# Two experts' weights scaled as a group of their own and used first, with the first segment's low halves on GpSimd

## The edit

The experts fall into two groups, the first two and the other six, each with scales of its own. Only the first group's gate and up pieces are reduced ahead of the first gate, with one product chain for both; the other reductions, spreads and scales stand in a list by unit (MAXIMA, SPREADS). In the first segment h goes to a ring of four buffers in SBUF and its low half is made by GpSimd, which also splits some experts' weights. The down sum of that segment is taken out twice, once for each group; for later segments h is scaled so that one factor fits both groups. Products of ones are issued ahead of the first gate (WARM). The attention weights are prepared from unit 32 on, not from unit 16.

```diff
+    MAXIMA = [(0, "w_scale", 1), (0, "w_max", (0, 2)), (1, "w_max", (0, 3)), (2, "w_max", (1, 1)), (3, "w_max", (1, 2)),
+              (4, "w_max", (1, 3)), (4, "w_diag", 2), (5, "w_scale", 2),
+              (7, "w_max", (2, 1)), (8, "w_max", (2, 2)), (9, "w_max", (2, 3)), (9, "w_diag", 3), (10, "w_scale", 3),
+              (14, "h_scales", 0)]
+    WARM = (22, 4, 9)
+    SPREADS = [(0, 1), (7, 2), (12, 3)]
+    LATE = {("d", 0): 1, ("d", 1): 5, ("g", 2): 6, ("u", 2): 6, ("g", 3): 7, ("u", 3): 8, ("d", 2): 11}
+    VECTOR_LOW = {(w, x): SL * x + v for w, v in (("g", -5), ("u", -4), ("d", 1)) for x in range(4 - (w == "d"), X)}
+    VECTOR_LOW.update({("d", 0): 2, ("g", 2): 6, ("u", 2): 6, ("d", 2): 11})
...
-    for x in range(1, X):
-        for w, lead in (("g", -1), ("u", 0), ("d", 5)):
-            act_at[SL * (x - 1) + lead].append(("w" + w + "_hi", x))
-            t = SL * (x - 1) + lead + 1
-            load[t] += SPARE
-            dve_at[t].append(("w" + w + "_lo", x))
...
+    load.update({t: -(T + 64) for t in range(NC)})
+    for x in range(X):
+        for w, lead in (("g", -6), ("u", -5), ("d", 0)):
+            t = LATE.get((w, x), max(SL * x + lead, 0))
+            if x or w == "d":
+                act_at[t].append(("w" + w + "_hi", x))
+                if (w, x) in VECTOR_LOW:
+                    dve_at[VECTOR_LOW[w, x]].append(("w" + w + "_lo", x))
+                    load[VECTOR_LOW[w, x]] += SPARE
+                else:
+                    pool_at[t].append(("w" + w + "_lo", x))
+    for t, kind, i in MAXIMA:
+        dve_at[t].append((kind, i))
+        load[t] += SPARE
+    for t, i in SPREADS:
+        held[t - 1] = held[t] = ("spread", i)
+        pe_at[t].append(("spread", i))
...
+        if s == 0:
+            take(NU_A + LAG + 1, "out_T", 0, "resid")
+        t = take(NC * (s + 1) + LAG + 1, "out_T", s + 1, "resid")
...
-    t = NC // 2
+    t = NC
...
-        later[n + LAG] = n + LAG + (n % NC == 0)
+        later[n + LAG] = n + LAG + (n % NC == 0 or n == NU_A)
...
+        NHF = 4
+        def h_sb(n):
+            return arena[:, 3 * n_raw + n % NHF * T:3 * n_raw + (n % NHF + 1) * T]
...
+        G, U, DN, Q, K, V = (0, 2), (1, 3), (4, 5), 6, 7, 8
...
+        def group(n):
+            return int(n % NC >= NU_A)
...
+        SPREAD = [(0, 2), (4, 1), (2, 2), (5, 1)]
...
+            for w in range(3):
+                load_w(w, 0)
+            for w in range(3):
+                for i in range(1, NP):
+                    load_w(w, i)
...
-                pe.matmul(misc_ps[:, 0:P], ones[:, :], max_diag[:, :], start=True, stop=True).then_inc(sem("spread"), 1)
+                for j in range(SPREAD[i][1]):
+                    made = pe.matmul(misc_ps[:, cols(j, P)], ones[:, :], max_diag[:, j, :], start=True, stop=True)
+                made.then_inc(sem("spread"), 1)
...
-                    pe.wait_ge(sem("h_lo"), n - NUP + 1)
+                    pe.wait_ge(low_of("u", c // SL), low_count("u", c // SL))
+                if n >= NC + NUP:
+                    pe.wait_ge(sem("h_lo"), n - NUP - NC + 1)
+                elif n >= NUP:
+                    pe.wait_ge(sem("h"), n - NUP + 1)
...
-                pe.wait_ge(sem("h_lo"), n + 1)
+                pe.wait_ge(sem("h_lo"), n - NC + 1) if n >= NC else pe.wait_ge(sem("h_lo_first"), n + 1)
                 if s == 0 and c % SL == 0:
-                    pe.wait_ge(sem("wd_lo"), c // SL + 1)
-                if c == 0 and s:
-                    pe.wait_ge(sem("down_evac"), s)
-                pe.matmul(down_ps[:, :], wd_lo[:, cols(c, P)], h_hi[:, i, :], start=c == 0, stop=False)
+                    pe.wait_ge(low_of("d", c // SL), low_count("d", c // SL))
+                if n == NU_A or c == 0 and s:
+                    pe.wait_ge(sem("down_evac"), s + 1)
+                first, last = c == 0 or n == NU_A, c == NC - 1 or n == NU_A - 1
+                pe.matmul(down_ps[:, :], wd_lo[:, cols(c, P)], h_hi[:, i, :], start=first, stop=False)
                 pe.matmul(down_ps[:, :], wd_hi[:, cols(c, P)], h_hi[:, i, :], start=False, stop=False)
-                pe.matmul(down_ps[:, :], wd_hi[:, cols(c, P)], h_lo[:, i, :], start=False, stop=c == NC - 1
+                pe.matmul(down_ps[:, :], wd_hi[:, cols(c, P)], h_lo[:, i, :], start=False, stop=last
...
+            def idle(k):
+                for _ in range(k):
+                    pe.matmul(gate_ps[0][:, 0:P], ones[:, :], ones[:, :], start=True, stop=True)
+            pe.wait_ge(sem("pool_half"), 1)
+            idle(WARM[0])
             pe.wait_ge(sem("pool_const"), 1)
             norm_T()
-            spread(G)
+            idle(WARM[1])
+            spread(0)
+            idle(WARM[2])
             for n in range(NG):
                 gate(n)
-            spread(U)
             for n in range(FIRST, LAST):
+                for kind, i in pe_at[n]:
+                    if kind == "spread":
+                        spread(i)
                 if NG <= n < NU:
                     gate(n)
                 if 0 <= n < NU:
                     up(n)
                 for i in down_in[n]:
                     down(i)
-                if n == 0:
-                    spread(DN)
...
+                act.activation(h_hi[:, n % NH, :], up_ps[n % NUP][:, :] if n >= NC else h_sb(n), ACT.Copy).then_inc(sem("h_hi"), 1)
+            def down_evac(e):
+                act.wait_ge(sem("down"), NC * e if e else NU_A)
+                if e:
+                    act.wait_ge(sem("out_T"), e)
+                act.wait_ge(sem("out_scale"), min(e + 1, 3))
+                act.activation(down_sb[:, :], down_ps[:, :], ACT.Copy, scale=out_scale[min(e, 2)]).then_inc(sem("down_evac"), 1)
...
+            def diagonal(i):
+                k, m = SPREAD[i]
+                dve.wait_ge(sem("w_max"), (2, 3, 9, 12)[i])
+                if i > 1:
+                    parts = amax_part[:, 0:2, :] if m == 2 else amax_part[:, 2:3, :]
+                    dve.tensor_reduce(cells(0, k, m), parts, AX.X, ALU.max).then_inc(sem("w_row"), 1)
+                    dve.wait_ge(sem("w_row"), i - 1)
+                if i:
+                    dve.wait_ge(sem("spread"), i)
+                for j in range(m):
+                    made = dve.tensor_scalar(max_diag[:, j, :], ident[:, :], amax_row[k + j], None, ALU.mult)
+                made.then_inc(sem("w_diag"), 1)
...
+            def group_scales(z):
+                dve.wait_ge(sem("w_scale"), 1 + 2 * z)
+                dve.tensor_scalar(h_first[z], scale[G[z]], 2.0 ** -H_EXP, None, ALU.mult)
+                dve.tensor_scalar(gu_unscale[z], unscale[G[z]], unscale[U[z]], 0.5 * 2.0 ** H_EXP, ALU.mult, ALU.mult
+                                  ).then_inc(sem("h_first"), 1)
+            def group_out(z):
+                dve.wait_ge(sem("w_scale"), 2 + 2 * z)
+                dve.wait_ge(sem("h_first"), z + 1)
+                dve.tensor_tensor(out_scale[z], gu_unscale[z], unscale[DN[z]], ALU.mult).then_inc(sem("out_scale"), 1)
...
                 dve.wait_ge(sem("silu"), n + 1)
                 dve.wait_ge(sem("up"), n + 1)
-                dve.scalar_tensor_tensor(up_ps[n % NUP][:, :], silu_sb[:, n % 3, :], h_scale, up_ps[n % NUP][:, :],
+                if n == 0 or n == NU_A:
+                    dve.wait_ge(sem("h_first"), group(n) + 1)
+                elif n == NC:
+                    dve.wait_ge(sem("h_scales"), 1)
+                if NHF <= n < NC:
+                    dve.wait_ge(sem("h_lo_first"), n - NHF + 1)
+                dve.scalar_tensor_tensor(up_ps[n % NUP][:, :] if n >= NC else h_sb(n), silu_sb[:, n % 3, :], (h_scale if n >= NC else h_first)[group(n)],
+                                         up_ps[n % NUP][:, :],
                                          ALU.mult, ALU.mult).then_inc(sem("h"), 1)
...
-            for i in range(NP):
-                piece_max("g", raw_g, G, i)
-            whole_max("g", G)
+            for w in range(2):
+                piece_max(w, 0, amax_row[w])
+            dve.wait_ge(sem("pool_const"), 1)
+            diagonal(0)
             dve.wait_ge(sem("hi"), 1)
             dve.tensor_tensor(xn_lo[:, 0, :], misc_ps[:, :], xn_hi[:, 0, :], ALU.subtract).then_inc(sem("lo"), 1)
+            weight_scale(0)
+            group_scales(0)
             weight_low("g", wg_hi, wg_lo, raw_g, G, 0)
...
             weight_low("u", wu_hi, wu_lo, raw_u, U, 0)
+            piece_max(2, 0, amax_row[DN[0]])
+            diagonal(1)
+            piece_max(0, 1, amax_part[:, 0, 0:1])
...
+                    elif kind == "h_scales":
+                        dve.wait_ge(sem("out_scale"), 2)
+                        dve.tensor_tensor(out_scale[2], out_scale[0], out_scale[1], ALU.max).then_inc(sem("out_scale"), 1)
+                        dve.wait_ge(sem("out_scale"), 3)
+                        dve.reciprocal(out_rec, out_scale[2]).then_inc(sem("out_rec"), 1)
+                        dve.wait_ge(sem("out_rec"), 1)
```

(174 more changed lines are left out.)

21 lines of the change are left out of this document (5 added, 16 removed).

## The computation

```python
def _L0_ffn_ref(hidden_states, Wg, Wu, Wd):
    x = hidden_states.reshape(-1, H)
    def expert_step(acc, w):
        wg, wu, wd = w
        h = jax.nn.silu(x @ wg) * (x @ wu)
        return (acc + h @ wd, None)
    acc, _ = jax.lax.scan(expert_step, jnp.zeros_like(x), (Wg, Wu, Wd))
x = x + 0.5 * _L0_ffn_ref(_layernorm(x), Wg, Wu, Wd)
x = x + _L0_attn_ref(_layernorm(x), Wq, Wk, Wv, Wo, bo)
x = x + 0.5 * _L0_ffn_ref(_layernorm(x), Wg, Wu, Wd)
```

## Baseline

| | |
|---|---|
| median of 3 runs | 2111.07 us |
| profiled execution, its own time | 2112.15 us |
| its span | 2110.3 us |
| TensorE matmul busy | 2069.3 us (98%) |
| VectorE busy | 1809.6 us (86%) |
| ScalarE busy | 1416.9 us (67%) |
| GpSimd busy | 406.8 us (19%) |
| TensorE idle in front of the up product, ended by VectorE's h_lo | 13.9 us, 34 times |

### Profiler output for the unedited kernel

How to read it: one execution, slowest core, us unless ns; L and a number is a source line. 1 busy time by engine, 2 the same in 40 slices (tenths; PEclk the granted TensorE clock), 3 DMA queues, 4 the chain that set the end, 5 groups by cost and what they waited for, 6 DMA issues and landing times.

```text
span 2110.3 us, 29383 instructions
## 1 busy us (share of the span) xinstructions
PE 2069.3 (98%) x9636; PEld 942.3 (45%) x9636; DVE 1809.6 (86%) x3046; ACT 1416.9 (67%) x2465; POOL 406.8 (19%) x328
## 2 busy tenths in 40 slices
PE   5999999999999999999999999999999999999999
PEld 2444444444444444444444444444444444444444
DVE  8877888889889988897989888888998899877776
ACT  5777667766776676668656776677667666666665
POOL 0000123212311322122112311222132213200000
PEclk9999999999999999999999999999999999999999
DMA  7000233022322221312222222141222223100000
GB/s 206 6 11 11 79 78 76 26 65 73 74 61 67 71 55 51 92 26 61 60 57 71 56 80 56 31 96 56 67 51 75 61 72 85 31 6 11 11 11 6
DMA packets 106185, 117.83 MB, mean 56 GB/s; under 512 B 53168, under 2 KB 83504, under 8 KB 106032
## 3 DMA queue, kind: packets, MB, share of 16 engines
q1 hardware_dynamic: 106032, 115.95, 21.4%
HBM read 86.31 MB, written 17.30 MB: 49 GB/s over the span
## 4 chain that ended last, share of the span: by engine, by line
PE 86%; DVE 7%; ACT 3%; issue 3%; DMA 0%; SPq 0%; ACTq 0%; DVEq 0%
PE bank L466 10%; PE bank L479 9%; PE bank L480 9%; PE bank L478 9%; PE bank L457 9%; PE bank L455 9%; PE bank L456 9%; PE bank L468 9%; PE bank L467 9%; DVE bank L725 3%; DVE h_lo L730 2%; ACT silu_sb L557 1%; DVE arena L839 1%; PE bank L528 1%; PE bank L508 1%
## 5 line engine op out<-in xcount | busy, mean ns | idle before, releaser
L557 ACT ACTIVATE silu_sb<-bank,scal 128x512 f32<-128x512 f32 x1024 | 704.0, 688 | 620.8 <-PE bank L457 616.8
L725 DVE SCALAR_TENSOR_TENSOR bank<-silu_sb,scal,bank 128x512 f32<-128x512 f32 x1024 | 769.0, 751 | 286.5 <-ACT silu_sb L557 281.9
L730 DVE TENSOR_TENSOR h_lo<-bank,h_hi 128x512 f16<-128x512 f32 x1024 | 695.1, 679 | 0.1
L563 ACT ACTIVATE h_hi<-bank 128x512 f16<-128x512 f32 x1024 | 605.2, 591 | 10.8 <-DVE bank L725 9.6
L466 PE MATMUL bank<-xn,wu_hi 128*128 128x512 f16 x1024 | 389.6, 380 | 17.6 <-DVE h_lo L730 13.9
L455 PE MATMUL bank<-xn,wg_hi 128*128 128x512 f16 x1024 | 389.0, 380 | 3.0 <-DVE wg_lo L719 3.0
L456 PE MATMUL bank<-xn,wg_hi 128*128 128x512 f16 x1024 | 388.9, 380 | 0.0
L457 PE MATMUL bank<-xn,wg_lo 128*128 128x512 f16 x1024 | 388.9, 380 | 0.0
L468 PE MATMUL bank<-xn,wu_lo 128*128 128x512 f16 x1024 | 388.6, 380 | 0.0
L467 PE MATMUL bank<-xn,wu_hi 128*128 128x512 f16 x1024 | 388.6, 379 | 0.0
L478 PE MATMUL bank<-h_hi,wd_lo 128*128 128x512 f16 x1024 | 388.1, 379 | 0.0
(11 more groups left out here) (113 smaller groups left out, 1216.2 us busy)
## 6 DMA issues: line engine op xcount, KB each, us to landing
arena<-rep_scratch SPq DMA_DIRECT2D x128, 512.0 KB, 7.0
rep_scratch<-arena SPq DMA_DIRECT2D x16, 512.0 KB, 2.6
x_tok<-in_L_attn_x SPq DMA_DIRECT2D x16, 256.0 KB, 5.3
term_scratch<-arena SPq DMA_DIRECT2D x8, 512.0 KB, 3.6
arena<-term_scratch SPq DMA_DIRECT2D x8, 512.0 KB, 3.2
arena<-rden_scratch SPq DMA_DIRECT2D x8, 512.0 KB, 8.5
out<-x_tok SPq DMA_DIRECT2D x16, 256.0 KB, 2.4
arena<-in_L_ffn_Wg SPq DMA_DIRECT2D x4, 512.0 KB, 6.1
```

Source lines behind the costliest of these rows:

```text
L557: act.activation(silu_sb[:, n % 3, :], gate_ps[n % NG][:, :], ACT.Silu, scale=unscale[G]).then_inc(sem("silu"), 1)
L563: act.activation(h_hi[:, n % NH, :], up_ps[n % NUP][:, :], ACT.Copy).then_inc(sem("h_hi"), 1)
L725: dve.scalar_tensor_tensor(up_ps[n % NUP][:, :], silu_sb[:, n % 3, :], h_scale, up_ps[n % NUP][:, :], ALU.mult, ALU.mult).then_inc(sem("h" ...
L730: dve.tensor_tensor(h_lo[:, n % NH, :], up_ps[n % NUP][:, :], h_hi[:, n % NH, :], ALU.subtract).then_inc(sem("h_lo"), 1)
```

## Timing with the edit

New time over old: 0.9979, so close to no change.

The changed kernel takes 2107.02 us (median of 15 runs, 2106.13 to 2108.52) against 2111.78 us (15 runs) before: 4.8 us less, a ratio of 0.9979 with a 95% interval of 0.9971 to 0.9987. The profiled execution took 2106.5 us, its span is 2104.7 us; it is the only one of the 15 whose mean granted clock is listed as 1.0 rather than 0.999, though four of the others took 2106.13 to 2106.51 us.

What follows compares the result with a forecast made beforehand. TensorE bounds the steady state, so only the start, held by VectorE's reductions, could shorten: 7 us gained by 47 us, 1 to 2 us given back, giving 2105.5 us, range 2101.5 to 2110.5 us.

Steps and rivals of the forecast that it cites:

- the 0.2% on which the largest chance was put: Whole kernel time: faster by over 0.2%, chance 0.62; within 0.2%, chance 0.27; slower, chance 0.11.
- The first gate was put at 14 us: Start of the kernel: two reductions of about 1.25 us before the first gate, not four, so it starts at 14 us.
- full clock thanks to the products of ones: First gate, at 14 us: it runs at full clock because products of ones are issued before it.
- VectorE was to set the pace until unit 8: First units: VectorE's queue still sets the pace until about unit 8, near 33 us; GpSimd about as busy, then TensorE full.
- The gain at 47 us: Products finished by 47 us: 123 against about 90 before, 33 times 0.21, so 7 us gained.
- the border between the groups, the extra transposes: Added wait at the group's border and extra transposes: with products of ones and low clock, give back 1 to 2 us.
- the low clock: TensorE after the gaps: a short stretch at low clock, counted within the 1 to 2 us given back.
- VectorE's weight lows: VectorE's queue among the first fourteen units: seven weight low halves, 5 us.
- its scales: VectorE's queue among the first fourteen units: scales, 4 us.
- The reductions (1.21 us each): VectorE's queue after the first gate: eight more reductions among the first fourteen units, 10 us.
- h (0.74 us each): VectorE's queue among the first fourteen units: fourteen h, 10 us.
- The way to slower that was named: First 32 units: GpSimd's low halves take about 2.1 us instead of 1.28, every unit waits, kernel takes 2117 us.

## Looking back

### Why the prediction came close, and which of its terms were off

The forecast was 2105.5 us and the measured time 2107.02 us. Of the 1.5 us between them 0.7 us is the kernel before, whose median is 2111.78 us in 15 runs and 2111.07 us in the three runs that the forecast started from; the gain was put at 5.6 us and measured as 4.8 us. The measured ratio, 0.21% faster, lies just over the 0.2% on which the largest chance was put, and its interval (0.13 to 0.29%) reaches to both sides.

The main cause of the measured 4.8 us: the first two experts' scale no longer waits for all reductions, and the first products run at the full clock, so that the first h starts at 17.84 us instead of 26.78 and unit 4 is 12.4 us ahead. Some 2.4 of these 8.9 us of the first h come with the products of ones, the rest with the scale and the order of the weights. Of the lead 7.2 us are given back up to unit 14, because the other reductions are not removed but moved among the units, where VectorE is the engine that sets the pace. That any of it lasts is due to h's low halves being on GpSimd. With the low halves put back on VectorE the kernel took 2111.66 us, as before the change (ratio 0.9999, 0.9990 to 1.0008); with GpSimd's low halves alone, in the old order, it took 2110.47 us. Either part alone is worth 0 to 1 us.

Point by point:

- The first gate was put at 14 us. It came at 14.59 us: the second of the two reductions waited 0.97 us for the up piece to land. In two profiled variants with the same start, in which it did not wait, the first gate came at 13.8 us.
- The first gate was to run at full clock thanks to the products of ones. It did: the first gate products are 0.21 us apart, 0.43 before. Without these products the kernel took 2109.63 us, 2.6 us more, with the first h 2.4 us later, so that over half of the gain was gone.
- VectorE was to set the pace until unit 8, near 33 us. It did, until 34.3 us. Nine reductions over an eighth of their columns gave 2104.74 us, 2.3 us less; five weight splits moved from GpSimd to VectorE gave 2108.65 us, 1.6 us more. GpSimd, nearly as busy as VectorE there, ended one wait of TensorE (1.49 us, for the low half of expert 1's up weight) but was not the limit of the kernel as changed.
- The gain at 47 us was counted as 7 us (123 products finished against about 90), and the border between the groups, the extra transposes and the low clock were to take back 1 to 2 us. In the profiled executions 112 and 86 products of the feed-forward are finished by 47 us: 26 more, 5.6 us, which is the forecast's count with its deduction. Each of the two counts was too high, and part of that cancels in their difference. By units the lead is 6.9 us at units 8 to 11, whose gates start between 34.3 and 40.2 us, 5.2 us at unit 14, near 47.6 us, and 5.7 us at the end.
- The terms that were mis-sized are VectorE's weight lows, put at 5 us for seven, and its scales, put at 4 us. The lows took 7.1 us (3.0, 2.4 and 1.7), because they stretch beside GpSimd: 1.00, 1.19 and 0.87 us on average for an instruction of 0.74 us. The small steps for the scales, diagonals included, took 6.7 us up to 50 us; one of them took 1.14 us instead of 0.17. The reductions (1.21 us each) and h (0.74 us each) took what they were put at.
- The low clock was the other term whose size was open. The profiled execution of the changed kernel has none of it after the start. In all five variants of the changed kernel that were profiled the granted clock is 0.83 from 30 to 40 us, which is worth up to 1.7 us of TensorE's time, and the other 14 timed runs of the changed kernel list a mean clock of 0.999, as those variants do in their profiles. But four of these 14 took 2106.13 to 2106.51 us, like the profiled one, so the listed clock does not explain the times. The profiled pair lies 5.7 us apart, the whole of what was forecast; why the median run gains 0.8 us less stays open.
- The attention weights, now prepared from unit 32 on instead of from unit 16, were not tried by themselves. The lead grows by 0.3 us from unit 14 to unit 31, so little of the gain can come from there.
- The way to slower that was named, GpSimd at 2.1 us for a low half, did not come: it took 1.26 us.

### What to carry to other kernels

A start that waits for a reduction over everything can be cut by giving the part that is used first a scale of its own; the rest of the reduction then has to fit into the slack of the engine that does it, and the gain is what that slack holds, not what was taken from the front. Move another of that engine's tasks away in the same change, and follow the lead unit by unit: it shows where it is given back. Where an engine's queue begins behind the first product, the clock of the first few products is on the path.

### What the runs showed of the hardware

VectorE's instructions beside a busy GpSimd fall into two classes. The h product, which reads one operand from SBUF and one from PSUM, kept its 0.73 to 0.75 us, and the reductions over 1024 columns kept 1.21 us, in every stretch. The weight low halves, which read two tensors from SBUF, took up to 1.64 us instead of 0.74; of the single-input multiplications on SBUF, two diagonals took 2.12 us (0.48 alone) and a step on two columns 1.14 us (0.17 alone). In the eight traces, between 8 and 70 us, every weight low half during which GpSimd was idle took 0.73 to 0.75 us, 71 of them.

The Trainium skill, "SBUF — State Buffer", section "SBUF: two separate sides", says that VectorE and GpSimd share one pair of SBUF ports under an exclusive lock, which a VectorE instruction needs when it runs in a two-port mode or when it reads two SBUF inputs (then only against a GpSimd instruction that reads SBUF), and that the later one waits. The trace agrees for the instructions with two SBUF inputs, which stretch, and for the h product with its one, which does not. The waits also have the lengths that such a lock gives: the step on two columns began at 31.28 us, 0.03 us after a subtraction of GpSimd, and ended at 32.42 us, 0.02 us after it; no single instruction was longer by more than 1.0 us, less than the 1.15 us of a subtraction. Why the single-input multiplications stretch and the reductions do not, no run here separates.

With the later reductions cut to an eighth of their columns, TensorE's clock fell to the lower of its two levels (1.2 GHz; granted 0.50 from 32.6 to 35.5 us) after TensorE had stood idle for 1.53 and 0.74 us close together. In the profiled execution of the change it stayed at the higher level (2.4 GHz) through two gaps of 1.95 and 1.78 us, so in these runs the length of a gap alone does not tell whether the clock falls.
